# Gated linear attention and channel mixing on eight cores: rows turned as 16-bit pairs, and the staging and ends reordered

**Profiler page.** The page is one execution under the profiler, slowest core; times in us unless marked ns, Lnnn a source line. Parts: engine busy times, 40 slices in busy tenths (PEclk is TensorE's granted clock), DMA queues, the critical chain, the costliest instruction groups (busy, mean ns, idle before and its releaser), DMA issues.

```text
span 2588.4 us, 56972 instructions; the slowest of 8 cores (2572.5 to 2588.4 us)
## 1 busy us (share of the span) xinstructions
PE 2459.0 (95%) x21117; PEld 1709.9 (66%) x21256; DVE 1384.5 (53%) x2233; ACT 1344.4 (52%) x1763; POOL 1151.9 (45%) x962
## 2 busy tenths in 40 slices
PE   7998999998998999999997999999997999999997
PEld 7677777786777877777753444444446677667763
DVE  6534344343333443334347766767763667666765
ACT  6645545555454655546635554555554444454442
POOL 0413433234322344333557666656623655555541
PEclk9999999999999999999998999999999999999998
DMA  7022233322332322332465576665559332333222
GB/s 240 24 65 79 58 92 89 81 72 63 94 91 73 78 66 69 89 81 73 154 224 159 161 197 163 161 197 167 156 165 291 134 118 90 122 131 121 89 88 98
DMA packets 310272, 308.05 MB, mean 119 GB/s; under 512 B 183152, under 2 KB 248944, under 8 KB 307952
## 3 DMA queue, kind: packets, MB, share of 16 engines
q1 hardware_dynamic: 307984, 297.07, 39.9%
q10 hardware_dynamic: 2016, 7.34, 1.0%
HBM read 161.23 MB, written 128.45 MB: 112 GB/s over the span
## 4 chain that ended last, share of the span: by engine, by line
PE 52%; POOL 10%; ACT 9%; issue 8%; DMA 8%; DVE 8%; SPq 4%; ACTq 0%; DVEq 0%; POOLq 0%
PE ps L521 21%; PE ps L369 11%; PE ps L537 10%; PE ps L358 5%; DMA ln_scr<-lnp 4%; PE ps L382 3%; POOL ebk L1688 2%; POOL kt_l L1690 2%; POOL ebk L1694 1%; DVE st L1244 1%; ACT ru L948 1%; DMA st_f<-woT 1%; DVE ru L1405 1%; POOL st_f L1719 1%; SPq L1932 1%
## 5 line engine op out<-in xcount | busy, mean ns | idle before, releaser
L369 PE MATMUL ps<-lnh,wq 128*128 128x256 bf16 x1920 | 316.4, 273 | 18.6 <-ACT kf L756 18.5
L369 PE MATMUL ps<-lnh,wk 128*128 128x256 bf16 x1920 | 315.2, 273 | 0.0
L358 PE MATMUL ps<-wv,lnh 128*128 128x512 bf16 x1023 | 306.9, 379 | 2.5
L537 PE MATMUL ps<-xk_h,wk_h 128*128 128x128 f16 x1792 | 302.4, 219 | 5.2 <-DVE u L1352 3.6
L537 PE MATMUL ps<-xk_h,wk_l 128*128 128x128 f16 x1792 | 302.4, 220 | 0.0
L537 PE MATMUL ps<-xk_l,wk_h 128*128 128x128 f16 x1792 | 302.4, 220 | 0.0
L369 PE MATMUL ps<-lnl,wk 128*128 128x256 bf16 x960 | 261.7, 273 | 0.0
L369 PE MATMUL ps<-lnl,wq 128*128 128x256 bf16 x960 | 261.7, 273 | 0.0
L1289 DVE TENSOR_TENSOR vt_l<-ps,vt_h 128x512 bf16<-128x512 f32 x66 | 44.8, 689 | 393.5 <-ACT vt_h L775 393.5
L1647 POOL TENSOR_TENSOR rrc<-rv,mhalf 128x1 f32<-128x1 f32 x33 | 18.2, 551 | 467.1 <-DVE rv L1334 467.1
L369 PEld LDWEIGHTS ps<-lnh,wq 128*128 128x128 bf16 x1920 | 185.7, 98 | 42.8 <-issue 21.9
(11 more groups left out here) (186 smaller groups left out, 6544.5 us busy)
## 6 DMA issues: line engine op xcount, KB each, us to landing
ou<-o_scr SPq DMA_DIRECT2D x33, 512.0 KB, 5.0
ln<-ln_scr SPq DMA_DIRECT2D x16, 1028.0 KB, 10.1
xt<-xN SPq DMA_DIRECT2D x16, 1024.0 KB, 6.6
o_scr<-os SPq DMA_DIRECT2D x16, 1024.0 KB, 5.3
x<-xN SPq DMA_DIRECT2D x16, 1024.0 KB, 7.7
x_scr<-x SPq DMA_DIRECT2D x16, 1024.0 KB, 6.0
r_scr<-rf SPq DMA_DIRECT2D x64, 256.0 KB, 4.5
x<-x_scr SPq DMA_DIRECT2D x16, 1024.0 KB, 6.6
```

Source lines behind the costliest of these rows:

```text
L358: m = t.matmul(out[:], xo[:, ci, js], wo[:, ci, half(h)], start=ci == 0 and n == 0, stop=ci == NCH - 1 and n == 2)
L369: m = t.matmul(out[:, os], wo[:, ci, ds], xo[:, ci, ts], start=k == 0 and ci == 0 and n == 0, stop=k == 1 and ci == NCH - 1 and n == 2)
L537: m = t.matmul(out[:, fs], wo[:, SLOT[i], c, fs], xo[:, SLOT[i], cs], start=f == 0 and c == 0 and n == 0 and opens(q, i), stop=f == 3 and ...
```

**Starting point.**

- time, median of 3 runs: 2596.32 us (2595.43 to 2658.59)
- profiled execution: 2589.9 us, span 2588.4 us
- spans of the eight cores: 2572.5 to 2588.4 us, granted clock 0.983 to 0.987
- TensorE busy: 2459.0 us (95%)
- VectorE, ScalarE, GpSimd busy: 1384.5, 1344.4, 1151.9 us
- HBM traffic over the span: 112 GB/s

**Reference program.**

```python
x = L0_attn_x                                   # (2, 16384, 1024) fp32
y = layernorm(x)
q = silu(y @ Wq.T); f = sigmoid(y @ Wk.T)
k, v, g = 1 - f, y @ Wv.T, log_sigmoid(f)       # 8 heads of 128
S_t = exp(g_t)[:, None] * S_{t-1} + k_t[:, None] * v_t[None, :]
o_t = q_t @ S_t
x = x + layernorm(rmsnorm(o, norm_w) @ Wo.T)
z = layernorm(x); z_prev = z shifted by one row
r = sigmoid((mu_r * z + (1 - mu_r) * z_prev) @ W_r)
k = (mu_k * z + (1 - mu_k) * z_prev) @ W_k
x = x + layernorm(r * (square(relu(k)) @ W_v))
```

**Patch.** The normalised rows of the second half were one fp32 tile `lnd`, turned by TensorE's fp32 transposes. They now are an fp16 high part and an fp16 rest, turned by two products with an fp16 identity that add up in one PSUM bank; the fp32 rows stand in `lnt` between (in `x2_w` for the warm-up chunk). In the first half every tile from 2 to 15 stages three blocks (before: two, then three for p = 3 to 10, then two), all behind the first scores; the next tile's rows are normalised and paired ahead of the last key copies. The passage and the first iterations of the first sweep change the order of a few operations; at the sweep's end the last turn comes after the first receptance product and the fetches of `wk2` are cut in two groups. In the last tile the receptance is read into a buffer of its own, ahead of the last stores, and gating and statistics go quarter by quarter.

```diff
+    ident_h = sb(ctx, "ident_h", [128, 128], F16)
...
+    with ExitStack() as raw:
+        rf_last = sb(raw, "rf_last", [128, 2, D], F32)
...
-        lnd = sb(raw, "lnd", [128, 2, D], F32)
+        lnd_h = sb(raw, "lnd_h", [128, 2, D], F16)
+        lnd_l = sb(raw, "lnd_l", [128, 2, D], F16)
...
+    lnt = sbB("lnt", [128, 2, 512], F32)
...
+    def normal_of(q, h):
+        return lnt[:, h, :] if q else x2_w[:, 0, half(h)]
+
+    def r_of(q):
+        return rf_last if q == L else rf4
...
     def stages_of(p):
-        if p == 2:
-            return [], [0, 1]
-        if p <= 10:
-            u = 2 + 3 * (p - 3)
-            return [u], [u + 1, u + 2]
-        return [], [26 + 2 * (p - 11), 27 + 2 * (p - 11)]
+        return range(3 * (p - 2), 3 * (p - 1))
...
     def late_stages(q):
-        return [34 + 2 * q, 35 + 2 * q] if 0 < q < L - 1 else []
+        return [40 + 2 * q, 41 + 2 * q] if 0 < q < 12 else []
...
 # TensorE, turn_chunk
-                    m = t.transpose(out[:, b * 128:(b + 1) * 128],
-                                    lnd[:, j, c * 128:(c + 1) * 128], ident[:])
+                    for n, part in enumerate((lnd_h, lnd_l)):
+                        m = t.matmul(out[:, b * 128:(b + 1) * 128], part[:, j, cs], ident_h[:],
+                                     start=b == 0 and n == 0, stop=b == 3 and n == 1)
...
-            first = 5 if q < 2 else 4
+            first = 6 if q < 2 else 4
...
             if q > 0:
-                products("r", q, xr_h, xr_l, SEVEN)
-            if q == L - 2:
+                products("r", q, xr_h, xr_l, SEVEN[:1])
+            if q == L - 1:
                 turn_chunk(L, 0)
                 turn_chunk(L, 1)
+            if q > 0:
+                products("r", q, xr_h, xr_l, SEVEN[1:])
...
 # ScalarE, normal
-            s.activation(out=lnd[:, j, :], in_=xb[:, j, :], func=AF.Identity,
-                         scale=aa[:, k:k + 1], bias=bb[:, k:k + 1]).then_inc(*mark("lnd", q, j))
+            for h in range(2):
+                s.activation(out=normal_of(q, h), in_=xb[:, j, half(h)], func=AF.Identity,
+                             scale=aa[:, k:k + 1],
+                             bias=bb[:, k:k + 1]).then_inc(*mark("lnt", q, j, h))
+            for h in range(2):
+                s.wait_ge(*done("lnt", q, j, h))
+                s.activation(out=lnd_h[:, j, half(h)], in_=normal_of(q, h),
+                             func=AF.Copy).then_inc(*mark("lnd_h", q, j, h))
...
 # ScalarE, the first half
         for p in range(2, L):
-            head, behind = stages_of(p)
+            b0, b1, b2 = stages_of(p)
             put_k(p, 0)
-            for u in head:
-                stage_scale(u)
+            ln_apply(p + 1, 0)
+            ln_apply(p + 1, 1)
             put_k(p, 2)
+            ln_pair(p + 1)
             put_k(p, 4)
             put_k(p, 6)
             gate(p)
-            for u in head:
-                stage_high(u, None)
             gla_scores(p - 1, 0)
             put_q(p, 0)
             put_q(p, 2)
-            ln_apply(p + 1, 0)
-            ln_apply(p + 1, 1)
-            ln_pair(p + 1)
+            stage_scale(b0)
             gla_out(p - 1, 0)
+            stage_high(b0, p + 1)
             gla_scores(p - 1, 1)
             put_q(p, 4)
+            stage_scale(b1)
             put_q(p, 6)
+            stage_high(b1, None)
             gla_out(p - 1, 1)
-            stage_scale(behind[0])
             put_v(p, 0, 0)
-            stage_high(behind[0], p + 1)
-            prep(p, 0)
+            stage_scale(b2)
+            prep_exp(p, 0)
+            stage_high(b2, None)
+            prep_high(p, 0)
+            prep_x(p, 0)
             put_v(p, 0, 1)
-            stage_scale(behind[1])
             put_v(p, 1, 0)
             prep(p, 1)
             put_v(p, 1, 1)
-            stage_high(behind[1], None)
...
 # ScalarE, end of the first sweep
-        s.wait_ge(*done("o_mm", L, 4))
-        fetch_halved("wk2", "high")
         receptance(L - 1, 1, 1)
         r_high(L, "a")
         receptance(L - 1, 0, 0)
-        k_previous(1)
+        s.wait_ge(*done("o_mm", L, 4))
+        fetch_halved("wk2", range(3))
         receptance(L - 1, 0, 1)
         r_high(L, "b")
         receptance(L - 1, 1, 0)
         first_product("r", L, ("c21", "r", L - 1))
-        fetch_halved("wk2", "")
+        k_previous(1)
+        fetch_halved("wk2", range(3, 7))
...
 # VectorE
+        def normal_low(q, j):
+            for h in range(2):
+                v.wait_ge(*done("lnd_h", q, j, h))
+                m = v.tensor_tensor(lnd_l[:, j, half(h)], normal_of(q, h), lnd_h[:, j, half(h)],
+                                    ALU.subtract)
+            m.then_inc(*mark("lnd", q, j))
...
         for p in range(2, L):
-            head, behind = stages_of(p)
+            b0, b1, b2 = stages_of(p)
             ln_stats(p + 1, 0)
             ln_stats(p + 1, 1)
+            ln_pair(p + 1)
             gla_scores(p - 1, 0)
-            for u in head:
-                stage_low(u)
             if p == 2:
                 gla_rms(0, 1)
             scan(p, 0)
-            ln_pair(p + 1)
+            stage_low(b0)
             gla_scores(p - 1, 1)
             scan(p, 1)
+            stage_low(b1)
             gla_rms(p - 1, 0)
             put_v(p, 0, 0)
             gla_rms(p - 1, 1)
-            stage_low(behind[0])
+            stage_low(b2)
             prep_qk(p, 0)
             put_v(p, 0, 1)
             put_v(p, 1, 0)
             prep_qk(p, 1)
             put_v(p, 1, 1)
-            stage_low(behind[1])
...
+        second_sum("v2", L)
+        fourth_sum("v2", L)
+        corner22("v2", L)
+        gated(L, 1, 1)
+        gated_stats(L, 1, 1)
+        gated(L, 0, 0)
+        gated_stats(L, 0, 0)
+        result(L - 1, 0)
+        result(L - 1, 1)
+        corner12("v2", L)
+        gated(L, 0, 1)
+        gated_stats(L, 0, 1)
+        moments(4, "f", L, 0)
+        corner21("v2", L)
+        gated(L, 1, 0)
+        gated_stats(L, 1, 0)
+        moments(5, "f", L, 1, last=0)
...
 # GpSimd, the first half
-            for u in head:
-                stage_sum(u)
             gate(p)
             if p == 2:
                 gla_rms(0, 1)
+            stage_sum(b0)
+            stage_sum(b1)
             gla_rms(p - 1, 0)
             gla_rms(p - 1, 1)
-            stage_sum(behind[0])
+            stage_sum(b2)
             prep(p, 0)
-            stage_sum(behind[1])
             prep(p, 1)
...
 # SyncE, the receptance of the last tile
+            elif q == L:
+                y.wait_ge(*done("r_in", L - 1))
+                y.wait_ge(*done("k2_lo", L, "b"))
+                y.wait_ge(*done("r_out0", L, 2))
+                y.wait_ge(*done("r_out1", L, 3))
...
-            y.dma_start(out=rf4[:], in_=r_scrc[:, 2 * q - 2:2 * q, :]).then_inc(
+            y.dma_start(out=r_of(q)[:], in_=r_scrc[:, 2 * q - 2:2 * q, :]).then_inc(
                 *mark("r_in", q, by=16))
```

More of the change, by code:

```diff
@@ L201, in build_program @@
     osq = sbA("osq", [128, H * CH], BF16)
+    mask4 = sbA("mask4", [128, 512], BF16)
+    ident = sbA("ident", [128, 128], F32)
     ctxA.close()
@@ L739, in ln_pair @@
                 if p > 3:
-                    s.wait_ge(*done("stage_l", stage_before_pair(p)))
-                    s.wait_ge(*done("stage_out", stage_before_pair(p)))
+                    s.wait_ge(*done("stage_l", stages_of(p - 2)[-1]))
+                    s.wait_ge(*done("stage_out", stages_of(p - 2)[-1]))
                 else:
@@ L782, in gate @@
             if p >= 2:
-                s.wait_ge(*done("pl", p - 1, 1))
+                s.wait_ge(*done("exp", "pl", p - 1, 1))
             s.activation(out=gp[:, :, fs], in_=kp[:, :, fs],
@@ L842, in gla_scores @@
                 if n == 0:
-                    s.wait_ge(*done("pl", 0, 1))
+                    s.wait_ge(*done("exp", "pl", 0, 1))
                     s.wait_ge(*done("qb", 0, 1))
@@ L930, in normal @@
                 s.wait_ge(*done("turned2", q - 1, j, 1))
-            s.activation(out=lnd[:, j, :], in_=xb[:, j, :], func=AF.Identity,
-                         scale=aa[:, k:k + 1], bias=bb[:, k:k + 1]).then_inc(*mark("lnd", q, j))
+            if q == 0:
+                s.wait_ge(*done("o_lo", 0, "b"))
+            elif q == 1 and j == 0:
+                s.wait_ge(*done("rms_mm", L, 1))
+                s.wait_ge(*done("o_out", L))
+            else:
+                s.wait_ge(*done("lnd", *((q, 0) if j else (q - 1, 1))))
+            for h in range(2):
[6 more added lines that the diff above has]
+                             func=AF.Copy).then_inc(*mark("lnd_h", q, j, h))
         def turn_chunk(q, j):
@@ L954, in r_previous @@
             s.wait_ge(*done("ln2T", q, 1, 1))
-            s.wait_ge(*done("ones_less"))
+            s.wait_ge(*done("setup", "less"))
             if q == 1:
@@ L999, in shift_x2, with fetch_halved @@
                          bias=bb[:, k:k + 1]).then_inc(*mark("fin_b", q, j))
```

(113 more changed lines are left out.)

46 lines of the change are left out of this document (15 added, 31 removed).

**Estimate beforehand.** TensorE was taken to set the time, so gains were its idling and lost clock: 35 + 12 - 5 (first half) + 10 (passage) + 6 (sweep's end) + 7 (last tile) = 65 us, giving 2531 us, range 2500 to 2572.

**Outcome.** Change in run time: +0.79%.

The changed kernel takes 2621.78 us (median of five runs, lowest 2611.17) beside 2596.32 us for the kernel before. The ratio is 1.0079, 95% interval 1.0053 to 1.0105: 0.8% slower, some 20 us, where 65 us less were forecast. Two of the five executions, with the granted clock of one die lowered, are left out of the ratio; the other three took 2611.17, 2616.39 and 2621.78 us. The profiled execution took 2611.17 us.

The account below looks back on a forecast made before the run.

Parts of the forecast that it names:

- The turn costs TensorE nothing: Second half's row turning: two 16-bit products of 128 columns cost TensorE about one fp32 turn, 0.12 us each; no gain.
- The copy and the subtraction find room beside TensorE: In the turning: the added ScalarE copy and VectorE subtraction, 33 times, about 40 us on each, fit beside TensorE.
- The subtraction's price: In the turning: the subtraction added on VectorE, 33 times, was put at about 40 us.
- 35 us of waits and 12 us of clock come back in the first half: First half: blocks moved behind the scores recover 35 of 44 us TensorE waits, and 12 of 24 us clock loss.
- the 47 less 5: First half: 35 us of waits plus 12 of clock gained, less 5 us for the last five tiles' third block.
- Passage 10 us and end of the sweep 6 us to gain: Passage and sweep's end: earlier normalising and split fetches cut TensorE's idling, bringing 10 and 6 us.
- The last tile, 7 us to gain: Last tile: reading its receptance ahead cuts TensorE's idling, 19.9 of the last 69 us, by 7 us.
- The strongest way to the other side: First-half tiles and turns: in-order VectorE and ScalarE delays, other gains zero, end at 2668 us; slower by over 2%: 0.03.
- The other part of that rival: First half: a block ahead of second scores and output copies costs 3 us more in each of 14 tiles.
- The chance of 0.35 for an outcome within 2%: Whole kernel: 0.35 for a time within 2% of the kernel before, beside 0.62 faster and 0.03 slower.

**Why the prediction was wrong.**

The forecast was 2531 us, the measured time 2621.78 us, 0.79% above the kernel before (interval 0.53 to 1.05%), outside the range and on the other side. The main cause: turning the rows as 16-bit pairs lengthens the chain of ScalarE and VectorE in the first sweep, and this costs about 35 us. With the fp32 turn alone put back, the changed kernel took 2581.38 us, 0.9946 of the kernel before in place of 1.0079; with the pair turn alone added to the kernel before, it took 2633.48 us, 1.0135. Of these 35 us 25 to 29 lie in the first sweep and 4 to 8 in the passage before it.

*The turn costs TensorE nothing: right.* 16 fp32 turns kept it busy for 1.91 us, the 32 products for 1.80 us.

*The copy and the subtraction find room beside TensorE: wrong, and this is the step that turned the sign.* I had them at 40 us on each engine and put their cost at nothing, on the ground that both have room; VectorE was busy 142 and ScalarE 112 of 200 us from 1500 to 1700 us. But in the sweep TensorE waits for a chain through all engines: the mix, the corner sums, the statistics, GpSimd's root, the residual, the fourth sum, and only then a bank for the next product. Each of these engines works in order, and the subtraction of the second chunk stands at the head of VectorE's iteration. In places the chain of waits runs through the new operations themselves; core 0 of the changed kernel (start, us, what; `lnt` is the fp32 row, `lnd_h` and `lnd_l` the pair, `rf` a receptance copy that frees a bank):

```profile
1721.91 0.86 ACT lnt L944 x2
1722.77 0.56 issue
1723.33 0.62 ACT lnd_h L949
1724.05 0.47 DVE lnd_l L1420
1724.52 0.09 issue
1724.68 1.76 DVE lnd_l L1420
1726.52 0.86 ACT lnt L944 x2
...
1729.47 0.58 ACT rf L999
1730.05 3.39 PE ps L522 x15
```

In most tiles that were read it does not. That the delay comes there from what stands behind the new operations in these engines' order is argued; what the removals show is that it goes with them. TensorE waited for the fourth sum 3.8 us between 1500 and 1900 us before the change, 13.1 us after, 1.6 us with the fp32 turn put back. From the first to the last receptance the median core took 563.3 us before, 590.8 us after, 565.5 us with the fp32 turn back: 25 us of the sweep and 4.5 of the passage are the turn's. With only the subtraction left out the sweep took 575.9 us, so it is 15 of these 25 us, and ScalarE's split passes and copy, by elimination, the other 10. TensorE's idle time grew by 20 of the 27.5 us of the sweep (13.8 to 33.7 us, medians); the rest, more busy time, stays open.

*The subtraction's price was too low as well.* It took VectorE 68.0 us in all, 2.06 us a chunk, where 40 were forecast; the passes on ScalarE cost 43 us more than the single normalising did, as forecast. One half takes 0.69 us (the median), so two would be 1.4 us. The changed kernel's timeline has 1.29 us for the two where the second began before GpSimd's sum, and 2.37 us where GpSimd's sum began first; VectorE and GpSimd, at two places:

```profile
1551.31 1.29 DVE L1420 TENSOR_TENSOR lnd_l<-lnt,lnd_h 128x512 f16<-128x512 f32 x2 [0.73 <-ACT lnd_h L949]
...
1552.00 1.73 POOL L1799 TENSOR_TENSOR ou<-ou 128x512 f32<-128x512 f32 x1 [0.56 <-DMA ou<-o_scr]
...
1630.93 2.37 DVE L1420 TENSOR_TENSOR lnd_l<-lnt,lnd_h 128x512 f16<-128x512 f32 x2 [0.73 <-ACT lnd_h L949]
1631.36 1.39 POOL L1799 TENSOR_TENSOR ou<-ou 128x512 f32<-128x512 f32 x1 [0.29 <-DMA ou<-o_scr]
...
1633.39 0.82 ACT L944 ACTIVATE lnt<-x,bb,aa 128x512 f32<-128x512 f32 x1 [1.56 <-DVE lnd_l L1420]
```

At 1630.93 GpSimd's sum begins at 1631.36, ahead of the second subtraction, which is read as 1.75 us from 1631.54 and ends only at 1633.3, after the sum's end at 1632.75. At 1551.31 GpSimd's sum begins at 1552.00, when the second subtraction is under way (it ends at 1552.60), and there it is the sum that takes longer, 1.73 us for 1.39. The last line is the price of the one fp32 buffer: ScalarE may not write the next chunk before this subtraction is done. The Trainium skill, "SBUF — State Buffer", section "SBUF: two separate sides", says that a VectorE operation with two SBUF inputs and a GpSimd operation that reads SBUF exclude each other for a whole instruction, whichever starts first. The two places agree with it (2.37 for 1.29 us on VectorE, 1.73 for 1.39 us on GpSimd); no run here moved GpSimd's work away to test it.

*35 us of waits and 12 us of clock come back in the first half: the mechanism was half seen, the gain was 9 us by the medians of the two profiles, 9 to 27 us over all runs with either order.* That the block at a tile's head stands in front of the key and score copies was read rightly: the waits for kf (15 us in the median of the cores, 18 on the slowest) went away. But I took it that a block moved behind the scores is out of the way. It now stands in front of the output copies and of the second scores, and what it waits for is late: its load was issued behind the two transposing DMAs, 6.4 us after it could have been, and ScalarE stopped for it 8.62 us in one tile, and 4 to 9 us in every tile from 200 us on of the two cores that were read. So the waits for A_l stayed (23.8 us for 24.9, medians): TensorE's waits from 200 to 1000 us were 29.9 us in the median of the cores after the change where 43.7 stood before, and the later tiles with their third block gave some 4 us of that back. With nothing but this load issued first the kernel took 2575.33 us, 0.9907 of the kernel before, and its first half ended at 1237.9 us in place of 1274.0, and at 1283.0 before the change: 45 us, beside the 47 less 5 that I had forecast. So the size was there, behind one more queue.

*Passage 10 us and end of the sweep 6 us to gain: wrong.* The passage grew by 11.3 us. 4.5 of it went with the turn, the rest with its new order: with the old order put back beside the fp32 turn it took 128.2 us instead of 135.0, and a wait of 9.5 us before the first receptance product went away. The sweep with the fp32 turn took 565.5 us for 563.3 and gained nothing that can be seen; in the 130 us behind the last receptance TensorE was idle for 2.3 us instead of 5.1 (medians), so the sweep's end gave 3 us of the 6.

*The last tile, 7 us to gain: right.* In the last 110 us TensorE was idle for 12.1 us instead of 19.3 (medians), 7 us. VectorE's wait of 6.4 us for the last tile's receptance in the kernel before is gone: it landed at 2573.2 us and was first used at 2590.7. From the last receptance to the end 607.4 us became 596.7, and 596 to 597 in every kernel with both the new last tile and the new end of the sweep; no run took the two apart, and the split is read from TensorE's idle time.

*The strongest way to the other side* named the longer normalising chain, 2 us in each of 15 turns, 30 us; 25 to 29 us were measured in the sweep. I had this mechanism and its size, but the forecast itself counted nothing of it, since I read room from busy shares. The other part of that rival, 3 us lost in each of 14 tiles of the first half, did not come. The chance of 0.35 for an outcome within 2% holds the measured time, though not for a reason that I gave. With the turn put back and the load issued first the kernel took 2531.66 us, 0.9787 of the kernel before (0.9766 to 0.9808). That this is the forecast's figure is partly luck: the passage still cost 7 to 8 us where 10 were to be gained, the first half gained more than forecast, and the kernel before ran 6 us faster beside it than in the first comparison.

**What to carry to other kernels.**

An engine that is busy 70% of the time may have no room where a chain runs through it: price an added operation by which wait ends behind it. Here 68 us more on VectorE and 43 us more on ScalarE cost 35 us of time, and the small waits of TensorE in that stretch already named the engine. Read such waits over all cores, as the slowest core of a run need not be like the slowest of another. When work is moved out of the way of one consumer, ask what stands behind it now and when its own data comes, down to the order in which a queue issues. When the strongest counter-mechanism comes out at a third or more of the gain, test it against the waits before giving it a small chance.

**What the runs showed of the hardware.**

- Issuing two transposing DMAs of 256 x 1024 16-bit elements kept SyncE's queue for 2.23 and 4.06 us (1.4 to 3.4 and 2.4 to 5.0 us over 14 tiles), and a plain load behind them was issued only then. Ahead of them it was issued as soon as its condition held; this alone shortened the first half by 36 us over 14 tiles (39 us with the fp32 turn put back).
- Two 16-bit products of 128 columns take TensorE as long as one fp32 transpose of 128 x 128 (1.80 against 1.91 us for sixteen), and the granted clock in the sweep was 1.00 with either.
- With fewer waits the granted clock was higher as well: at 400 to 600 us it read 0.97 with TensorE busy 189.54 and 190.75 us, and 1.00 with 199.57 us.
